# Queries and keys projected with the feature on the partitions, their norms by a product with ones

### Which function is being tuned?

```python
xn = layernorm(x)                                  # x: 8 x 2048 x 1024
def attn(x):                                       # x is xn
    k, v = split(x @ Wkv, 64)                      # one key and value head for all 16 heads
    q = (layer_norm(x, gamma) @ Wq)                # 16 heads of 64
    k, v = concat([null_k, k]), concat([null_v, v])   # 2 null keys
    q, k = l2norm(q) * q_scale, l2norm(k) * k_scale
    sim = q @ k.T * 8.0                            # causal, first 64 rows free
    return softmax(sim) @ v @ Wout
def ffn(x):                                        # W1, W2 rounded to -1, 0, 1 by their mean size
    return relu(x @ quant(W1).T + b1) @ quant(W2).T + b2
out = x + attn(xn) + ffn(xn)
```

### Which lines change?

Queries and keys are projected by pairs of heads, 512 tokens at a time, with weights and tokens in exchanged roles, so that the feature comes out on the partitions. A unit (the keys of a block, or a pair's queries) is 8 products of 512 columns. ScalarE squares it, TensorE multiplies the squares (float32r) by a block matrix of ones `blkr`, which gives each head's sum on all of its 64 partitions, ScalarE makes logarithm and exponential of 512 elements, and VectorE multiplies straight into `QO` or `khsT`. The transposes are gone, on TensorE as by DMA. There is one buffer for squares and one for scales. The scores of a pair wait for that pair's unit alone; units are spread two to six steps apart. The null keys' scores come in groups of two to eight pairs. `Wq` is loaded and prepared in quarters of 256 columns. More of the jobs that round the feed-forward weights lie in attention, 120 where there were 105. The removed lines that are left out stand in the functions above.

```diff
 PREL = [("ln1", 0, 0), ("ln2", 0, 0), ("ln1", 0, 1), ("ln2", 0, 1), ("ln3", 0, 0), ("xt", 0), ("ln1", 0, 2),
         ("ln2", 0, 2), ("ln3", 0, 1), ("xt", 1), ("ln1", 0, 3), ("ln2", 0, 3), ("ln3", 0, 2), ("xt", 2),
-        ("ln3", 0, 3), ("kvmm", 0, 0), ("kvmm", 0, 1), ("xt", 3), ("kvmm", 0, 2), ("kvmm", 0, 3)]
...
+        ("ln3", 0, 3), ("wga", 0), ("wga", 1), ("wgp", 0, 2), ("wga", 2), ("xt", 3), ("wga", 3), ("wgp", 0, 3),
+        ("s8",), ("nk",), ("k", 0, 0, 8), ("cm", 0), ("sq", ("k", 0)), ("cen", 0), ("ss", ("k", 0)), ("rs", ("k", 0)),
+        ("mul", ("k", 0)), ("q", 0, 0, 0, 8), ("sq", ("q", 0, 0)), ("cen", 1), ("v", 0, 0), ("v", 0, 1),
+        ("ss", ("q", 0, 0)), ("rs", ("q", 0, 0)), ("mul", ("q", 0, 0)), ("nulls",),
+        ("q", 0, 1, 0, 4), ("wgp", 1, 0), ("wgp", 1, 1), ("wgp", 1, 2), ("wgp", 1, 3), ("xld", 1)]
...
-def put_half(b, l, I, parts, slack=2):
+def put_chunk(b, l, key, parts):
+
     for k in range(parts):
-        put(b, l + k, "q", I, k * 8 // parts, (k + 1) * 8 // parts)
+        put(b, l + k, *key, k * 8 // parts, (k + 1) * 8 // parts)
     l += parts
-    put(b, l, "qsq", I)
...
+    put(b, l - 1, "sq", key)
+    put(b, l, "ss", key)
+    put(b, l, "rs", key)
+    put(b, l + 1, "mul", key)
+
+
+def put_values(b, l, B):
     for k in range(4):
-        put(b, l + k, "kvmm", B, k)
...
+        put(b, l + k // 2, "v", B, k)
+    put(b, l + 2, "vev", B)
+
+
+def put_null(b, l, B, g):
+    put(b, l, "null", B, g)
+    put(b, l + 1, "nexp", B, g)
 
 
...
+for _p in range(2, NP):
+    put_chunk(0, 4 * _p - 6, ("q", 0, _p), 2)
+    if _p % 2 == 1:
+        put_null(0, 4 * _p - (1 if _p == 7 else 2), 0, _p // 2)
...
             elif kind == "null":
-                b, q = s[1], s[2]
+                b, g = s[1], s[2]
+                p0, p1 = NGROUP[b][g]
                 work_wait(pe, s)
                 pe.wait_ge(s_nkst, 2)
-                queries_ready(b, q)
...
+                pe.wait_ge(s_qmul, NP * b + p1)
+                for p in range(p0, p1):
+                    mm = pe.matmul(bank(s)[0:32, :], nkst[:, 32 * p:32 * p + 32], QO[:, p, b * BW:(b + 1) * BW],
+                                   start=(p == p0), stop=(p == p1 - 1))
                 mm.then_inc(s_nsc, 1)
-            elif kind == "kvmm":
...
             elif kind == "q":
-                I, c0, c1 = s[1], s[2], s[3]
-                B, hh, i = half(I)
+                b, p, c0, c1 = s[1], s[2], s[3], s[4]
                 if c0 == 0:
-                    if I >= 4:
...
+                    work_wait(pe, s[:3])
+                    tokens_ready(b)
+                    if b == 0:
+                        pe.wait_ge(s_cen, p + 1)
                 for c in range(c0, c1):
-                    if I == 0:
-                        pe.wait_ge(s_cen, c + 1)
-                    mm = pe.matmul(qbank(I), xnT[:, c, i * 128:(i + 1) * 128], Wqb[:, c, hh * 512:hh * 512 + 512],
+                    mm = pe.matmul(bank(s[:3]), Wqb[:, c, p * 128:(p + 1) * 128], xnT[:, c, b * BW:(b + 1) * BW],
                                    start=(c == 0), stop=(c == ND - 1))
                 if c1 == ND:
-                    mm.then_inc(s_qmm, 1)
+                    mm.then_inc(s_um, 1)
+            elif kind == "ss":
+                key = s[1]
+                work_wait(pe, s)
+                pe.wait_ge(s_blkr, 1)
+                pe.wait_ge(s_sq, UIDX[key] + 1)
+                pe.matmul(bank(s), blkr[:], sq[:], start=True,
+                          stop=True).then_inc(s_ss, 1)
...
         def scores(st):
             b, p, c = STEPS[st]
             j0 = max(0, c - 4 * b) * 128
-            if c == 0 and p % 4 == 0:
-                queries_ready(b, p // 4)
+            if c == 0:
+                pe.wait_ge(s_qmul, NP * b + p + 1)
                 pe.wait_ge(s_khs, b + 1)
...
             elif kind == "cen":
-                hh = s[1]
...
+                p = s[1]
+                ve.wait_ge(s_cm, p // 2 + 1)
+                w = Wqb[:, :, p * 128:(p + 1) * 128]
+                m = bank(("cm", p // 2))[:, 128 * (p % 2):128 * (p % 2) + 128]
+                ve.tensor_tensor(w, w, m.unsqueeze(1).broadcast_to([128, ND, 128]), ALU.subtract).then_inc(s_cen, 1)
+            elif kind == "vev":
                 B = s[1]
-                ve.wait_ge(s_kvsq, B + 1)
...
+                ve.wait_ge(s_vmm, B + 1)
+                ve.tensor_copy(vones[:, 4 * B:4 * B + 4, 0:64],
+                               bank(("v", B))[:, 0:256].rearrange("p (k e) -> p k e", k=4)).then_inc(s_v, 1)
+            elif kind == "mul":
+                key = s[1]
+                u = UIDX[key]
+                ve.wait_ge(s_urs, u + 1)
+                src = bank(key)
+                if key[0] == "k":
+                    ve.wait_ge(s_s8, 1)
+                    ve.scalar_tensor_tensor(khsT[:, key[1] * BW:(key[1] + 1) * BW], src, s8col[:, 0:1], rs[:],
+                                            ALU.mult, ALU.mult).then_inc(s_khs, 1)
                 else:
-                    ve.wait_ge(s_kT, 16 * B)
...
+                    b, p = key[1], key[2]
+                    ve.tensor_tensor(QO[:, p, b * BW:(b + 1) * BW], src, rs[:],
+                                     ALU.mult).then_inc(s_qmul, 1)
...
-            elif kind == "qt0":
...
+            elif kind == "wga":
+                c = s[1]
                 ac.wait_ge(s_gam, 16)
-                ac.wait_ge(s_wq[4 * hh + c // 2], 16)
...
+                ac.wait_ge(s_wq[0], 16)
+                ac.mul(Wqb[:, c, 0:256], wq32[:, c, 0:256], gam[:, c:c + 1]).then_inc(s_wga, 1)
+            elif kind == "sq":
+                u = UIDX[s[1]]
+                ac.wait_ge(s_um, u + 1)
+                if u > 0:
+                    ac.wait_ge(s_ss, u)
+                ac.activation(sq[:], bank(s[1]), AF.Square).then_inc(s_sq, 1)
+            elif kind == "rs":
+                u = UIDX[s[1]]
+                ac.wait_ge(s_ss, u + 1)
+                if u > 0:
+                    wait_mul(ac, UNITS[u - 1])
+                ac.activation(rs[:], bank(("ss", s[1])), AF.Ln, bias=tiny[:, 0:1]).then_inc(s_uln, 1)
+                ac.wait_ge(s_uln, u + 1)
+                ac.activation(rs[:], rs[:], AF.Exp, scale=-0.5).then_inc(s_urs, 1)
             elif kind == "nexp":
-                b, q = s[1], s[2]
-                ac.wait_ge(s_nsc, 2 * b + q + 1)
+                b, g = s[1], s[2]
+                n = NIDX[b, g]
+                ac.wait_ge(s_nsc, n + 1)
                 ac.wait_ge(s_set, 3)
                 ac.wait_ge(s_negC, 1)
-                if b + q > 0:
-                    ac.wait_ge(s_av, NP * b + 4 * q)
-                ac.activation(nexpT[0:32, :], wbank(("null", b, q))[0:32, :], AF.Exp,
+                if n >= 2:
+                    b2, g2 = NULLS[n - 2]
+                    ac.wait_ge(s_av, NP * b2 + NGROUP[b2][g2][1])
+                ac.activation(nexpT[0:32, n % 2, :], bank(("null", b, g))[0:32, :], AF.Exp,
                               bias=negC[0:32, 0:1]).then_inc(s_nexp, 1)
 
...
-            elif kind == "kvT":
...
-        for hh in range(2):
...
+        for g in range(4):
+            sy.dma_start(out=wq32[:, :, g * 256:g * 256 + 256],
+                         in_=Wqr[:, :, g * 256:g * 256 + 256]).then_inc(s_wq[g], 16)
```

More of the change, by code:

```diff
@@ L30, in make_consts @@
     blk = np.zeros((128, 128), np.float32)
-    blk[0:64] = 1.0
+    blk[0:64, 0:64] = 1.0
+    blk[64:128, 64:128] = 1.0
     return {
@@ L122, in put_ln @@
         put(b, l + 4 * d + 1 + d * k, "ln3", B, k)
[L125 to L145, removed]
+put(0, 0, "q", 0, 1, 4, 8)
+put(0, 0, "sq", ("q", 0, 1))
+put(0, 0, "v", 0, 2)
+put(0, 0, "v", 0, 3)
+put(0, 0, "vev", 0)
+put(0, 0, "cm", 1)
+put(0, 0, "cen", 2)
+put(0, 1, "ss", ("q", 0, 1))
+put(0, 1, "rs", ("q", 0, 1))
+put(0, 2, "mul", ("q", 0, 1))
+put(0, 2, "cen", 3)
+put_null(0, 3, 0, 0)
+for _g in (2, 3):
+    for _k in range(4):
+        put(0, 1 + 8 * (_g - 2) + _k, "wgp", _g, _k)
+    put(0, 5 + 8 * (_g - 2), "cm", _g)
+    put(0, 6 + 8 * (_g - 2), "cen", 2 * _g)
+    put(0, 8 + 8 * (_g - 2), "cen", 2 * _g + 1)
+for _p in range(2, NP):
+    put_chunk(0, 4 * _p - 6, ("q", 0, _p), 2)
+    if _p % 2 == 1:
+        put_null(0, 4 * _p - (1 if _p == 7 else 2), 0, _p // 2)
+put_ln(0, 3, 1, 1)
+put(0, 13, "xld", 2)
+put_values(0, 21, 1)
+put_chunk(0, 24, ("k", 1), 2)
+put_chunk(0, 27, ("q", 1, 0), 2)
+put_chunk(1, 0, ("q", 1, 1), 2)
+put_null(1, 4, 1, 0)
+for _p in range(2, NP):
+    put_chunk(1, 6 * _p - 7, ("q", 1, _p), 4)
+    if _p % 2 == 1:
+        put_null(1, 6 * _p - 1, 1, _p // 2)
+put_ln(1, 2, 2, 3)
+put(1, 28, "xld", 3)
+put_values(1, 41, 2)
+put_chunk(1, 44, ("k", 2), 4)
+put_chunk(1, 50, ("q", 2, 0), 4)
+put_chunk(1, 56, ("q", 2, 1), 4)
+put_null(2, 0, 2, 0)
+put_ln(2, 2, 3, 3)
+for _p in range(2, NP):
+    put_chunk(2, 6 * _p - 11, ("q", 2, _p), 4)
+put_null(2, 14, 2, 1)
+put_null(2, 38, 2, 2)
+for _p in range(NP):
+    put_chunk(2, 37 + 6 * _p, ("q", 3, _p), 4)
+put(2, 85, "wold")
```

(166 more changed lines are left out.)

275 lines of the change are left out of this document (72 added, 203 removed).

### What does the profiler show before the change?

How to read it: one execution, slowest core, us unless ns; L and a number is a source line. 1 busy time by engine, 2 the same in 40 slices (tenths; PEclk the granted TensorE clock), 3 DMA queues, 4 the chain that set the end, 5 groups by cost and what they waited for, 6 DMA issues and landing times.

```text
span 950.2 us, 16980 instructions; the slowest of 8 cores (936.5 to 950.2 us)
## 1 busy us (share of the span) xinstructions
PE 825.5 (87%) x5801; PEld 405.2 (43%) x5880; DVE 366.2 (39%) x496; ACT 436.7 (46%) x597; POOL 146.8 (15%) x167
## 2 busy tenths in 40 slices
PE   2565667788786789999989999999999999999998
PEld 2223234344453445555544444444444444444443
DVE  4477359564766546566577800000010000000000
ACT  2335358697787879989954300232003310134000
POOL 3413123132121121211110031100010001100000
PEclk9778669897889959999989999999999999999999
DMA  8719389887885597676597522100211001200101
GB/s 235 247 30 226 93 220 230 158 206 185 244 254 143 104 252 218 189 210 232 199 255 254 171 105 89 45 0 1 89 45 45 0 23 67 89 1 1 45 23 45
DMA packets 84417, 125.13 MB, mean 132 GB/s; under 512 B 51184, under 2 KB 52224, under 8 KB 84336
## 3 DMA queue, kind: packets, MB, share of 16 engines
q1 hardware_dynamic: 82048, 121.00, 45.0%
q0 software_dynamic: 1424, 2.97, 1.9%
q10 hardware_dynamic: 864, 0.07, 0.1%
HBM read 100.10 MB, written 14.68 MB: 121 GB/s over the span
## 4 chain that ended last, share of the span: by engine, by line
PE 66%; ACT 8%; DMA 7%; issue 7%; DVE 5%; SPq 5%; POOL 0%; ACTq 0%; DVEq 0%; POOLq 0%
PE ps L618 23%; PE pw L642 12%; PE pav L642 12%; ACT attnT L940 7%; PE ps L563 5%; DMA QO<-qhat 4%; PE pav L583 4%; PE pw L549 3%; PE pw L532 3%; PE pw L500 2%; DMA wq<-Wq 2%; DMA stg<-W2T 1%; SPq L1046 1%; DVE Wqb L752 1%; DVE pabs L682 1%
## 5 line engine op out<-in xcount | busy, mean ns | idle before, releaser
L940 ACT ACTIVATE attnT<-ps,negC 128x1024 bf16<-128x1024 f32 (+1 forms) x320 | 300.0, 984 | 68.4 <-PE ps L563 67.2
L969 ACT ACTIVATE h_sb<-ps,b_sb 128x512 bf16<-128x512 f32 x128 | 87.9, 687 | 305.0 <-PE ps L618 305.0
L618 PE MATMUL ps<-xnT,W1q 128*128 128x512 bf16 x1000 | 221.9, 382 | 1.4 <-issue 0.2
L563 PE MATMUL ps<-QO,khsT 64*128 64x512 bf16 (+3 forms) x640 | 123.5, 380 | 46.7 <-ACT attnT L940 27.3
L618 PEld LDWEIGHTS ps<-xnT,W1q 128*128 128x128 fp8e4 x1024 | 100.8, 98 | 122.3 <-issue 3.2
L1002 POOL TENSOR_TENSOR attnT<-attnT,mask 128x256 bf16<-128x256 bf16 x128 | 88.6, 703 | 356.9 <-ACT attnT L940 353.8
L583 PEld LDWEIGHTS pav<-vones,attnT 128*128 128x128 bf16 x2176 | 103.7, 101 | 85.7 <-issue 46.0
L583 PE MATMUL pav<-vones,attnT 128*128 128x65 bf16 x2176 | 124.6, 200 | 13.4 <-DVE o_sb L828 6.8
L849 DVE TENSOR_TENSOR stg<-pav,stg 128x512 f32<-128x512 f32 x16 | 11.1, 691 | 274.4 <-PE pav L642 274.4
L642 PE MATMUL pav<-W2q,h_sb 128*128 128x512 fp8e4 x512 | 112.1, 379 | 0.0
L642 PE MATMUL pw<-W2q,h_sb 128*128 128x512 fp8e4 x512 | 112.1, 379 | 0.0
(11 more groups left out here) (93 smaller groups left out, 385.5 us busy)
## 6 DMA issues: line engine op xcount, KB each, us to landing
stg<-W1T SPq DMA_DIRECT2D x64, 512.0 KB, 5.9
stg<-W2T SPq DMA_DIRECT2D x64, 512.0 KB, 5.1
xr_sb<-x SPq DMA_DIRECT2D x16, 512.0 KB, 8.6
y<-stg SPq DMA_DIRECT2D x15, 512.0 KB, 2.9
xw<-x SPq DMA_DIRECT2D x24, 256.0 KB, 4.1
ypart<-xw SPq DMA_DIRECT2D x24, 256.0 KB, 5.2
stg<-ypart SPq DMA_DIRECT2D x12, 512.0 KB, 4.0
wq<-Wq SPq DMA_DIRECT2D x8, 512.0 KB, 16.3
```

What stands on the lines that cost most here:

```text
L563: mm = pe.matmul(ps[:, 2 * (st % 2) + hh, 0:512 - j0], khsT[64 * hh:64 * hh + 64, c * 128:(c + 1) * 128], QO[64 * hh:64 * hh + 64, p, b * ...
L618: mm = pe.matmul(ps[:, k % 4, :], W1q[:, c, fc * 128:(fc + 1) * 128], xnT[:, c, g * BW:(g + 1) * BW], start=(c == 0), stop=(c == ND - 1))
L940: ac.activation(attnT[:, st % 6, :, j0:512], ps[:, 2 * (st % 2):2 * (st % 2) + 2, 0:512 - j0], AF.Exp, bias=negC[:, 0:1]).then_inc(s_exp, 1)
L969: ac.activation(h_sb[:, fc, :], ps[:, k % 4, :], AF.Relu, bias=b1_sb[:, fc:fc + 1]).then_inc(s_h, 1)
```

### How long did it take before?

| what | us |
|---|---|
| time, median of 3 runs (lowest to highest) | 954.72 (952.45 to 980.56) |
| the profiled execution: its own time, its span | 951.95, 950.2 |
| start, up to the first scores | 57.0 |
| block 0, 32 steps | 78.7 |
| block 1, 64 steps | 84.0 |
| block 2, 96 steps | 128.5 |
| block 3, 128 steps | 140.4 |
| feed-forward part | 461.6 |
| busy: TensorE, ScalarE, VectorE, GpSimd | 825.5, 436.7, 366.2, 146.8 |

### Faster or slower?

The kernel now needs 2.7% more time.

The changed kernel took 980.64 us, where the kernel before took 955.0 (medians of four runs each): the ratio is 1.0269, 95% interval 1.0232 to 1.0305, slower. The forecast was 923 us.

What follows compares the result with a forecast made beforehand. The prediction held that no engine is full in blocks 0 to 2, where the round trip through the transposes ends the waits. Savings of 9 + 19 + 0 + 4 = 32 us off 954.7 gave 923 us, 904 to 946 in 8 of 10 cases.

Steps and rivals of the forecast that it cites:

- ScalarE's idle time was taken as room: Blocks 1 and 2: ScalarE at about 73 of 84 and 117 of 128 us; block 1 stays near 84, block 2 falls to 124.
- the 9 of the sum: Block 1: the count of units that the prediction used to price ScalarE's added work there, beside 15 in block 2.
- the prediction's sum: Whole kernel: savings of 9 us (first scores), 19 (block 0), 0 (block 1) and 4 (block 2), 32 off 954.7 us.
- Block 3 was said not to move by more than 2 us: Block 3: hangs on ScalarE's exponentials, so it should not move by more than 2 us.
- The start: Before block 0: first scores need only the first quarter of Wq and no transposes, so 48 instead of 57 us.
- Block 0 was forecast at 60 us: Block 0: with narrow exponentials and much slack, it should fall from 79 to about 60 us.
- The transposes' waits: Blocks 0 to 2: scores wait 18.5 us for DMA transposes into QO; the change takes the transposes away.
- The feed-forward part: Behind attention: TensorE is full there, so it should not move by more than 2 us.
- the price of the square: ScalarE, each unit: one square still costs 0.59 us.
- about 1.8 us for a unit on ScalarE: ScalarE, each unit: square, logarithm and exponential, all priced like the square, where a half took about 1.1 us.
- The rival: Each unit's chain stalls ScalarE's exponentials 1 us in 33 units: about 956 us; no chance of its own (slower: 0.07).

### Why was the prediction wrong?

The prediction was 32 us less; measured were 25.6 us more. Its direction and its size were wrong, and the main cause is this: in blocks 1 and 2 the work of a unit does not run beside the steps, but between them. By the medians of the cores these two blocks grew from 210 to 251 us. With logarithm and exponential made 8 columns wide 29 of these 41 us came back, with the chain of a unit (square, product with ones, logarithm, exponential, multiplication) set one step later 20, and with both 37. Block 3 added 11 us for another reason, and the start gave 25 back. These runs stand on the changed kernel with plain copies for its DMA transposes, which took 973.8 us, where the kernel before took 950.7 beside it; the copies moved no stage by more than 1 us.

- **ScalarE's idle time was taken as room. This is the step that failed.** The prediction priced ScalarE's busy time in blocks 1 and 2 at 73 and 117 us (measured 77.5 and 120.0; block 1 has 10 units, not the 9 of the sum), and concluded from blocks of 84 and 128 us that it fits. But the scores of a step wait for the exponential of two steps before, so TensorE can be ahead by two steps at most, and what ScalarE does between two exponentials stands in the loop. In a unit of block 2 logarithm and exponential cost 1.34 us of the loop, which is what they take (0.69 and 0.63 us). Narrowed to 8 columns, with every wait kept, the kernel went from 973.8 to 944.0 us. ScalarE's idle time did not take the work in: it was 25.5 us in block 2 before and 29 after. Before, it was nearly all a wait for the scores that TensorE makes between two exponentials (21.5 us ahead of 72 of them). No run adds such work to the kernel before; that its idle time was no room is read from the changed kernel. TensorE's own added work, 13.6 and 16.1 us in the two blocks, was not priced either; with both edits block 2 took 124.6 us, less than the 126.6 before, with the added products still there, but at a granted clock of 0.95 instead of 0.86. What they cost at the lower clock stays open.
- **The chain was set too tight, which the prediction's sum did not price.** The square stands in the same step as the last products that it needs, and waits for them, 12.2 us in block 2. With the whole chain one step later it waits 0 us, and the kernel went from 973.8 to 956.9 us with the same instructions. A part of that wait moved to the logarithm (1.3 to 9.4 us).
- **TensorE's clock is part of the price.** Behind the logarithm and exponential of every second unit TensorE idles 1.56 us, and in the unit followed in the trace the next pairs of products take 1.01 instead of 0.59 us, at the lower of its two clock levels (1.2 and 2.4 GHz). The granted clock in block 2 was 0.87; it was 0.94 with the narrow logarithm and 0.93 with the later chain, and TensorE's busy time fell from 117.8 to 108.6 us for the same products in the former. But the kernel before had 0.86 in this block: the change did not bring the low clock there (in block 1 it fell from 0.89 to 0.85), and what the clock alone is worth no run shows. In block 1 of the slowest core the narrow logarithm left the clock at 0.86 and took 7.6 us of work from ScalarE, and the block was 7.5 us shorter: that much is the work alone. The Trainium skill, "TensorE: Matmul & The Clock Gate", section "HAM oscillation — how this bites in real kernels", describes a loop in which TensorE waits for DMA in every round and starts the next round at the lower clock. The trace agrees in that products of 1.01 us stand behind a pause of 1.56 us; here the wait is for ScalarE, and the clock fell behind 8 of the 15 units in block 2.
- **Block 3 was said not to move by more than 2 us, and moved by 11 in the median of the cores.** The change's fifth weight job a pair (a load of feed-forward weights and their rounding on VectorE) was overlooked as a cost. SyncE issues the loads behind stores of the output product, and stands 86 us at those that have not landed (78 us before the change). With five loads a pair VectorE waits 28 us for them (2 us before) and is busy 103.5 us (86.7 before), and TensorE waits 11.5 us for evacuations that stand behind its jobs. With four jobs a pair block 3 took 133 instead of 149 us, VectorE waited 0.5 us and TensorE 0.3; which counts, the late loads or VectorE's work, was not separated. The kernel went from 973.8 to 962.7 us, and the feed-forward part, which got 8 jobs back, stayed at 461. Pulling those jobs forward had bought nothing there.
- **The start was mis-sized, to the good.** The first scores were forecast at 48 us for 57 and came at 39.6: a quarter of `Wq`, the keys' unit and one unit of queries are enough to begin.
- **Block 0 was forecast at 60 us and took 73.** Even the 5.5 us that it gave belong to the start: counted from the first exponential instead of the first scores, it took 69.4 us where it had taken 67.7. A pair has only four steps there, and its unit must pass square, sum, logarithm, exponential and product in them. With logarithm and exponential over 8 columns this block fell by 7.5 us, so ScalarE's chain is part of it. What the rest consists of was not tried.
- **What held.** The transposes' waits are gone: the scores had waited 18.5 us for them, now they wait 1.7 us, once, for a multiplication. The feed-forward part did not move. And the price of the square, 0.59 us, was right, as nearly was about 1.8 us for a unit on ScalarE (0.60 + 0.69 + 0.63, or 1.92). The Trainium skill, "ScalarE: Activation LUTs", section "What ACT_TABLE_LOAD costs", gives an activation with a pointer as bias some 280 ns and 0.833 ns a column, by which an estimate for 512 columns is 707 ns and for 8 columns 287; the logarithm's 688 and 303 ns agree.
- **The rival was the better forecast.** The prediction named, as the strongest way to the other side, that a unit's chain stalls the exponentials by 1 us in each of 33 units, and gave it 956 us; a kernel slower by over 2% it held to be possible at 0.07. The runs show this mechanism, and more than the 1 us: blocks 1 and 2, with 25 units, grew by 41 us, or 1.6 us a unit.

### What carries over to other kernels?

Idle time of an engine in a loop where two engines feed each other through a double buffer need not be room: ask what the other engine does meanwhile, and price added work in series until a run with that work narrowed says otherwise. A chain of several engines that is laid between the steps of a loop wants slack where one engine takes over from another; here one step between the last products and the square, with no instruction changed, was worth 17 us. And work that is pulled forward into a stage must pay there: eight jobs moved out of a stage that did not need the time cost 11 us in the one that received them.

### What was not expected of the hardware?

In block 2 of the changed kernel the granted clock fell during or just behind 7 of 8 pauses of 1.56 us on TensorE, and one of 7 pauses of 0.92 or 0.93 us. Narrowing 15 logarithms and exponentials, by 12 us in all, shortened this block by 20 us on the slowest core, with the clock at 0.94 instead of 0.87. Plain DMA copies in 256 KB pieces cost this kernel as much as the DMA transposes of the same tiles: no stage moved by more than 1 us.
